# Kronecker experts: first and second up products interleaved, middle products in a ring of four groups, norms of the chunk behind on ScalarE

## Chip, cores and metric

The kernel runs on one core of a Trainium2 chip. The metric is the device time of one execution in microseconds (us). Engines: TensorE (PE; its weight loads are listed as PEld), VectorE (DVE), ScalarE (ACT), GpSimd (POOL), SyncE (SP, which issues the DMAs here).

## What is computed

Six layers over x of 4 x 1024 x 256, each followed by a layer norm. The change lies in the last, a mixture of Kronecker experts. Each row of 1024 numbers (four tokens) is a 32 x 32 matrix `xs`:

```python
def kmoe(x_flat, W_router, A, B, scale, bias, d_in1, d_in2, d_out1, d_out2, top_k):
    logits = x_flat @ W_router.T
    vals, idx = jax.lax.top_k(logits, top_k)
    probs = jax.nn.softmax(vals, axis=-1)
    xs = x_flat.reshape(-1, d_in1, d_in2)
    Ag = A[idx]
    Bg = B[idx]
    Y = jnp.einsum('nkoi,nij,nkpj->nkop', Ag, xs, Bg)
    out = jnp.einsum('nkop,nk->nop', Y, probs).reshape(-1, d_out1 * d_out2)
    return out * scale + bias
...
    h = kmoe(x_flat, W_up, A_up, B_up, scale_up, bias_up, D1, D2, F1, F2, TOP_K)
    h = jax.nn.gelu(h, approximate=False)
    y = kmoe(h, W_down, A_down, B_down, scale_down, bias_down, F1, F2, D1, D2, TOP_K)
...
x = _layernorm(x + _L1_ffn_ref(x, L1_ffn_W_up, ...), axis=-1)
```

There are 64 experts, two per row, 32 x 32 to 64 x 64 (up) and back (down).

## The kernel before

The last layer runs in four chunks of 256 rows, taken as 128 pairs (a pair is two rows on the two halves of the 128 partitions). Each engine has its own program, written out by hand; semaphores order them. A chunk has these stages on TensorE, in this order: `gather_up` (the second table's rows for the chosen experts, by matmuls with one-hot columns), `up`, `route_down` (the down router, line 2221, and the choice of experts), `gather_down` twice (the tables of the down experts, line 2261), `down` (two products in turn, lines 2283 and 2300), the first `gather_up` of the next chunk, `turn_back` (adds the result to the residual in `zc`).

The stage `up(c)` has two products. The **first products** (line 2195): 16 groups of eight pairs, eight matmuls a group, from `xb` (the tokens, spread out) and `g1`, into two banks of the PSUM tile `ring`. DVE (line 2514) and ACT (line 2385) each copy one half of a group into the **middle** products `mid`, which lie in `g3`, the tile `Z`, with room for all 16 groups. The **second products** (line 2208): eight doubles (two groups each) of 32 matmuls from `g2` (tile `XT`) and `mid`, again into banks of `ring`. DVE reads each bank with scale and bias into `ht` (line 2524, two per double), ACT applies Gelu in place (line 2392). `ht` lies in `xb`, whose tokens are used up once all first products are done: so every first product comes before every second one. The router reads `ht`; GpSimd copies it into `h` (line 2117) for the down stage.

`ring` has six banks. A group of first products takes two of them, three groups in turn (`first_bank`); a double takes two, three in turn (`second_bank`).

Two more things run inside `up(c)` when c > 0: the layer norm of the chunk behind. DVE computes the variance after the third copy, ACT the square root after its fifth copy (`root`, a table load for Sqrt, then one back to Gelu with a dummy activation), DVE scale and shift (`rstd`, `shift`) after the eighth copy and eight norms (line 2598), one after each of the last eight copies. SP's program waits for the eighth norm, then stores the chunk's output (line 2086), loads the residual of the next chunk (line 2066) and the down table `b_down` (line 2076).

A float32 matmul leaves two matmul records and two weight-load records in the trace.

Of the kernel before, what the change touches and what calls it, by code (L numbers as in the profile page):

```python
# [1945 lines left out]
def kronecker_experts(nc, a, weights, landed, LOADS, first, turned, tokens, kept_x, kept_xt, spilled, SPILLS, ident, out):  # L1946
# [11 lines left out]
    with ExitStack() as ctx:  # L1958
# [12 lines left out]
        y = m.sb("y_s", [P, 2, W1, W1])  # L1971
        up_raw = y[:, 0, :, :].rearrange("p t n -> p (t n)")[:, 0:CH]
# [41 lines left out]
        up_kept, up_turned = m.sem("up_kept_k"), m.sem("up_turned_k")  # L2014
        slices_ready, pe_passed = m.sem("slices_ready_k"), m.sem("pe_passed_k")
# [120 lines left out]
        def _(pe):  # L2136
# [44 lines left out]
            def up(c):  # L2181
                pe.wait_ge(xb_made, PARTS * K2 * (c + 1))
                pe.wait_ge(kept_act, (c * GATHERS + 2 * JOBS) // 2 + 2)
                pe.wait_ge(kept_dve, (c * GATHERS + 2 * JOBS) // 2 + 2)
                if c:
                    pe.wait_ge(y_kept, c * GROUPS // 4)
                for g in range(GROUPS):
                    if g >= 3:
                        pe.wait_ge(mid_act, c * GROUPS + g - 2)
                        pe.wait_ge(mid_dve, c * GROUPS + g - 2)  # L2190
                    for i in range(G // 2):
                        pair = g * G + 2 * i
                        for r2 in range(2):
                            half = slice(r2 * W2, (r2 + 1) * W2)
                            mm = pe.matmul(ring[:, first_bank(g) + r2, i * P:(i + 1) * P],  # L2195
                                           xb[half, pair:pair + 2, :].rearrange("p n x -> p (n x)"),
                                           g1[half, pair:pair + 2, :].rearrange("p n f -> p (n f)"), start=True, stop=True)
                    mm.then_inc(s1_ready, 1)
                for d in range(DOUBLES):
                    pe.wait_ge(mid_act, c * GROUPS + min(d + 14, GROUPS))  # L2200
                    pe.wait_ge(mid_dve, c * GROUPS + min(d + 14, GROUPS))
                    if d >= 3:
                        pe.wait_ge(biased, c * GROUPS + 2 * (d - 2))
                    for i in range(G):
                        for o in range(2):
                            for r2 in range(2):
                                at, unit = o * W2, r2 * W2 + d * G + i
                                mm = pe.matmul(ring[r2 * W2:(r2 + 1) * W2, second_bank(d, o), i * W2:(i + 1) * W2],  # L2208
                                               g2[at:at + W2, unit, :], mid[at:at + W2, unit, :], start=True, stop=True)
                            if i == G - 1:  # L2210
                                mm.then_inc(s2_ready, 1)

# [136 lines left out]
        def mid_of(g):  # L2349
            return mid[:, :, :].rearrange("p (r m) f -> p r m f", r=2)[:, :, g * G // 2:(g + 1) * G // 2, :]  # L2350
# [5 lines left out]
        def _(act):  # L2356
# [10 lines left out]
            def gather(c, phase):  # L2367
# [14 lines left out]
            def up(c):  # L2382
                for g in range(GROUPS):
                    act.wait_ge(s1_ready, c * GROUPS + g + 1)
                    act.copy(mid_of(g)[W2:P, :, :, :], first_of(g)[W2:P, 1, :, :, :]).then_inc(mid_act, 1)  # L2385
                    if g == 4:
                        if c:
                            root(c - 1)
                        act.activation(warm[:, :], eps[:, :], ACT.Gelu)  # L2389
# [65 lines left out]
        def _(dve):  # L2455
# [42 lines left out]
            def gather(c, phase):  # L2498
                if c == 0 and phase == 1:
                    dve.wait_ge(spilled, 16 * SPILLS)  # L2500
                for i in range(1, JOBS, 2):
# [9 lines left out]
            def up(c):  # L2511
                for g in range(GROUPS):
                    dve.wait_ge(s1_ready, c * GROUPS + g + 1)
                    dve.tensor_copy(mid_of(g)[0:W2, :, :, :], first_of(g)[0:W2, 0, :, :, :]).then_inc(mid_dve, 1)
                    if c and g == 2:
                        variance()
                    if c and g == 7:
                        scale_and_shift(c - 1)
                    if c and g >= 8:
                        norm(g - 8)  # L2520
                for d in range(DOUBLES):
                    for o in range(2):
                        dve.wait_ge(s2_ready, c * GROUPS + 2 * d + o + 1)
                        dve.scalar_tensor_tensor(ht[:, :, 2 * d * G:2 * (d + 1) * G].rearrange("p f (n o) -> p o f n", o=2)[:, o, :, :],  # L2524
                                                 ring[:, second_bank(d, o), :].rearrange("p (n f) -> p f n", n=G),
                                                 scale_u[:, 0:1], bias_u[:, :].unsqueeze(2).to_broadcast([P, W2, G]),
                                                 ALU.mult, ALU.add).then_inc(biased, 1)

# [63 lines left out]
            def scale_and_shift(c):  # L2592
                dve.wait_ge(std_ready, c + 1)
                chain.link(dve.reciprocal(rstd[:, :], std[:, :]))
                chain.link(dve.scalar_tensor_tensor(shift[:, :], total[:, :], -0.5, rstd[:, :], ALU.mult, ALU.mult))
# [39 lines left out]
            scale_and_shift(CHUNKS - 1)  # L2635
            for t in range(TILES):
# [160 lines left out]
```

## Time and profile before

| | us |
|---|---|
| median of 3 runs | 2463.2 (2460.3 to 2465.25) |
| the profiled execution, its own time | 2464.4 |
| its span on the core | 2462.6 |
| PE busy | 2265.3 (92%) |
| DVE busy | 1811.2 (74%) |
| ACT busy | 1363.4 (55%) |
| POOL busy | 334.3 (14%) |

The span is the profiled execution from first to last instruction on the core; the own time is what the same execution took by the device's clock. Busy times are sums over instructions; matmuls overlap, so a busy PE can still be short of its peak rate. A wait is listed with the instruction that ended it; "issue" means that the engine waited for nothing that the profile shows.

### The profile page before, as it was taken

The numbers are of one execution on the slowest core, as the hardware profiler recorded it, in microseconds if no ns is written. First come the engines' busy times: TensorE is split into PE (matmuls) and PEld (weight loads), VectorE is DVE, ScalarE is ACT, GpSimd is POOL, SyncE is SP. The second block draws the span as 40 slices with busy tenths as digits, with TensorE's granted clock in tenths as the row PEclk, the third lists the DMA queues.
The fourth block names the chain that finished last, engine by engine and source line by source line (L and its number), as shares of the span: only waits on it lengthen the run. The fifth ranks groups of instructions, "written<-read, shape, count | busy, mean of one in ns | idle before, by whom it ended". The sixth has DMA issues, their size and how long they took to land. (4 is left out here: it accounts for less than half of the span.)

```text
span 2462.6 us, 51518 instructions
## 1 busy us (share of the span) xinstructions
PE 2265.3 (92%) x21558; PEld 1330.8 (54%) x21558; DVE 1811.2 (74%) x2985; ACT 1363.4 (55%) x2318; POOL 334.3 (14%) x191
## 2 busy tenths in 40 slices
PE   7999999999999888799999999987998888897977
PEld 4532222222222266367777777775664467777765
DVE  1888888888888157399989999993577856757565
ACT  4477777777777847265555455554222344545443
POOL 3400000000000001300000000000302354443430
PEclk9999999999999999899999999998999999999998
DMA  7453223223220020100000000001001321212110
GB/s 185 128 85 46 27 35 44 27 37 43 27 27 1 1 65 21 34 1 1 1 1 1 1 1 1 1 1 40 1 1 70 127 67 37 53 39 53 45 46 19
DMA packets 83699, 88.67 MB, mean 36 GB/s; under 512 B 18947, under 2 KB 67750, under 8 KB 82342
## 3 DMA queue, kind: packets, MB, share of 16 engines
q1 hardware_dynamic: 83494, 85.79, 16.4%
q8 instruction: 147, 2.41, 0.4%
q14 instruction: 58, 0.48, 0.1%
HBM read 60.19 MB, written 25.17 MB: 35 GB/s over the span
## 5 line engine op out<-in xcount | busy, mean ns | idle before, releaser
L420 DVE TENSOR_REDUCE top<-scores 128x1 f32<-128x1024 f32 x512 | 602.7, 1218 | 108.3 <-PE scores L256 108.2
L403 ACT ACTIVATE XT<-front 128x512 f32<-128x512 f32 x1024 | 552.8, 600 | 153.2 <-PE front L267 140.7
L267 PE MATMUL front<-qs,ks 99*128 99x512 bf16 x1024 | 347.9, 384 | 8.7 <-ACT XT L403 4.6
L256 PE MATMUL scores<-ks,qs 96*128 96x512 bf16 x1024 | 342.7, 382 | 4.9 <-DVE top L420 4.9
L267 PEld LDWEIGHTS front<-qs,ks 99*128 99x128 bf16 x1024 | 97.7, 97 | 324.7 <-ACT XT L403 237.8
L1010 ACT ACTIVATE act_t<-pw_e 128x1024 f32<-128x1024 f32 x32 | 32.8, 1026 | 234.7 <-PE pw_e L920 234.7
L1090 DVE SCALAR_TENSOR_TENSOR both<-both,picks,expd 128x1024 f32<-128x1024 f32 x128 | 162.3, 1280 | 0.0
L256 PEld LDWEIGHTS scores<-ks,qs 96*128 96x128 bf16 x1024 | 100.3, 98 | 100.5 <-DVE top L420 12.5
L1083 DVE TENSOR_TENSOR both<-sim 128x1024 f32<-128x1024 f32 x128 | 150.6, 1219 | 0.0
L981 ACT ACTIVATE expd<-both,shift 128x1024 f32<-128x1024 f32 x128 | 138.2, 1141 | 4.2 <-DVE both L1083 3.7
L784 POOL TENSOR_SCALAR X<-X,rstd_t,shift_t 128x256 f32<-128x256 f32 x32 | 17.4, 559 | 846.8 <-DVE shift_t L690 846.8
L898 PE MATMUL pg<-XT,spare 128*128 128x512 f32 x256 | 123.6, 606 | 9.2 <-DVE early L1029 9.2
L276 PE MATMUL front<-XT 128*32 128x512 f32 x960 | 127.9, 605 | 0.0
L2106 POOL TENSOR_SCALAR xb<-hot_d,own_k 128x1024 f32<-128x1024 f32 x28 | 106.9, 3819 | 119.2 <-DMA hot_d<-kept_xt 117.7
L898 PE MATMUL pu<-XT,spare 128*128 128x512 f32 x256 | 121.5, 597 | 0.0
L920 PEld LDWEIGHTS pw_e<-XT,spare 128*128 128x128 f32 x1024 | 119.4, 192 | 2.1 <-issue 0.5
L920 PE MATMUL pw_e<-XT,spare 128*128 128x128 f32 x1024 | 119.5, 275 | 0.0
L1285 POOL TENSOR_TENSOR X<-X,Z 128x1024 f32<-128x1024 f32 x8 | 18.5, 2348 | 742.8 <-ACT Z L1567 742.8
L938 PE MATMUL po_m<-spare,early 128*128 128x256 f32 x512 | 119.2, 387 | 0.0
L945 PE MATMUL po_m<-up,weighted 128*128 128x256 f32 x512 | 115.8, 379 | 0.0
L945 PEld LDWEIGHTS po_m<-up,weighted 128*128 128x128 f32 x512 | 97.2, 190 | 25.1 <-issue 12.7
L938 PEld LDWEIGHTS po_m<-spare,early 128*128 128x128 f32 x512 | 97.1, 195 | 12.6
(334 smaller groups left out, 3869.0 us busy)
## 6 DMA issues: line engine op xcount, KB each, us to landing
qs<-q_parts SPq DMA_DIRECT2D x96, 128.0 KB, 6.7
ks<-k_parts SPq DMA_DIRECT2D x96, 128.0 KB, 7.3
hot_d<-kept_xt SPq DMA_DIRECT2D x112, 64.0 KB, 2.1
q_parts<-spare SPq DMA_DIRECT2D x16, 384.0 KB, 3.0
k_parts<-spare SPq DMA_DIRECT2D x16, 384.0 KB, 2.9
X<-in_x SPq DMA_DIRECT2D x8, 512.0 KB, 9.0
kept_x<-Z SPq DMA_DIRECT2D x4, 1024.0 KB, 3.9
kept_xt<-XT SPq DMA_DIRECT2D x8, 512.0 KB, 3.5
```

The costliest lines, as they stand in the source:

```text
L256: mm = pe.matmul(scores[:, slot, half * CH:(half + 1) * CH], qs[0:STACK, u % SLOTS, h, q * P:(q + 1) * P], ks[0:STACK, u % SLOTS, h, half ...
L267: pe.matmul(scores_t[:, n % BANKS, :], ks[0:ROWS, u % SLOTS, h, kb * P:(kb + 1) * P], qs[0:ROWS, u % SLOTS, h, qh * CH:(qh + 1) * CH], sta ...
L276: mm = pe.matmul(acc[h * 32:(h + 1) * 32, :], v_of(u // NG * KB + kb, (u % NG * HG + h) * (HD + 1), 2 * HD), probs[:, t % DEPTH, h, :], st ...
L403: act.activation(probs[:, t % DEPTH, h, :], scores_t[:, n % BANKS, :], ACT.Exp, scale=float(HD) ** -0.5).then_inc(probs_ready, 1)
L420: dve.tensor_reduce(top[:, n % TOPS:n % TOPS + 1], scores[:, slot, :], AX.X, ALU.max).then_inc(job_read, 1)
L898: mm = pe.matmul(dst[:, :], w[:, k, f * P:(f + 1) * P], XT[:, k, c * CH:(c + 1) * CH], start=(k == 0), stop=(k == DT - 1))
L920: mm = pe.matmul(pw[:, e, :], down[:, k, e * P:(e + 1) * P], XT[:, k, j * P:(j + 1) * P], start=(k == 0), stop=(k == DT - 1))
L938: mm = pe.matmul(po[:, 0:D], h[:, c % DEPTH, f, t * P:(t + 1) * P], wd[:, f, :], start=(f == 0), stop=False)
L945: mm = pe.matmul(po[:, 0:D], weighted[:, e, :], up[:, e, :], start=False, stop=(e == ET - 1))
L981: act.activation(expd[:, head, :], both[:, head, :], ACT.Exp, bias=shift[:, k % KEPT, head:head + 1]).then_inc(exp_ready, 1)
L1083: dve.tensor_tensor(both[:, head, :].rearrange("p (x y) -> p x y", x=NX), xk.unsqueeze(2).to_broadcast([P, NX, NK]), yk.unsqueeze(1).to_br ...
L1090: dve.scalar_tensor_tensor(both[:, head, :], both[:, head, :], picks[:, j % KEPT, head, TOPK - 1:TOPK], expd[:, head, :], ALU.is_ge, ALU.m ...
```

## The change

First and second products alternate. TensorE issues four groups of first products, then for each double its second products followed by the next two groups. The middle products live in a ring of four groups (`ROOMS`) in the tile `y_s` instead of all 16 groups in `Z`. Since first products are still to come when the first results are ready, `ht` moves out of `xb` into `Z` (`g3`). First products now take turns in four banks of `ring` (two groups), second products between the two banks of `pr` and the last two of `ring`. Since a down gather writes `Z`, it waits until GpSimd has copied `ht` (`h_kept`); since `y_s` and `pr` hold the result of the chunk before, TensorE's `up` waits until that was added (`z_added`). ACT's root comes after its fourth copy. The eight norms go from DVE to ACT, one after each Gelu from the second on and two after the last; in the last chunk, which has no `up` behind it, they stay on DVE.

```diff
-        mid, h = g3, g1
+        h = g1
...
-        ht = xb[:, :, :].rearrange("p n x -> p (n x)").rearrange("p (f n) -> p f n", f=W2)
+        ht = g3.rearrange("p n f -> p (n f)").rearrange("p (f n) -> p f n", f=W2)
...
+        mid = y[:, :, :, :].rearrange("p r t n -> p (r t n)").rearrange("p (g r m f) -> p g r m f", g=ROOMS, r=2, f=W2)
...
         def first_bank(g):
-            return g % (RING // 2) * 2
-
-        def second_bank(d, o):
-            return (d + 1) % (RING // 2) * 2 + o
+            return g % 2 * 2
+
+        def second_bank(d):
+            return pr if d % 2 else ring[:, ROOMS:RING, :]
...
-                for g in range(GROUPS):
-                    if g >= 3:
-                        pe.wait_ge(mid_act, c * GROUPS + g - 2)
-                        pe.wait_ge(mid_dve, c * GROUPS + g - 2)
+                if c:
+                    pe.wait_ge(z_added, c * 4)
+
+                def first_products(g):
+                    if g >= 2:
+                        pe.wait_ge(mid_act, c * GROUPS + g - 1)
+                        pe.wait_ge(mid_dve, c * GROUPS + g - 1)
...
-                for d in range(DOUBLES):
-                    pe.wait_ge(mid_act, c * GROUPS + min(d + 14, GROUPS))
-                    pe.wait_ge(mid_dve, c * GROUPS + min(d + 14, GROUPS))
-                    if d >= 3:
-                        pe.wait_ge(biased, c * GROUPS + 2 * (d - 2))
+                def second_products(d):
+                    pe.wait_ge(mid_act, c * GROUPS + 2 * d + 2)
+                    pe.wait_ge(mid_dve, c * GROUPS + 2 * d + 2)
+                    if d >= 2:
+                        pe.wait_ge(biased, c * GROUPS + 2 * (d - 1))
...
+                for g in range(ROOMS):
+                    first_products(g)
+                for d in range(DOUBLES):
+                    second_products(d)
+                    if d < DOUBLES - 2:
+                        first_products(2 * d + 4)
+                        first_products(2 * d + 5)
...
+                if phase == 2:
+                    act.wait_ge(h_kept, 4 * (c + 1))
...
+                for g in range(ROOMS):
+                    keep_mid(g)
+                if c:
+                    root(c - 1)
+                act.activation(warm[:, :], eps[:, :], ACT.Gelu)
                 for d in range(DOUBLES):
+                    if d < DOUBLES - 2:
+                        keep_mid(2 * d + 4)
+                        keep_mid(2 * d + 5)
                     act.wait_ge(biased, c * GROUPS + 2 * d + 2)
                     act.activation(ht[:, :, 2 * d * G:2 * (d + 1) * G], ht[:, :, 2 * d * G:2 * (d + 1) * G], ACT.Gelu
                                    ).then_inc(h_ready, 1)
+                    if c and d:
+                        norm(c - 1, d - 1)
+                if c:
+                    norm(c - 1, TILES - 1)
+
+            def norm(c, t):
+                if t == 0:
+                    act.wait_ge(shift_ready, c + 1)
+                act.activation(zc[:, t, :], zc[:, t, :], ACT.Identity, bias=shift[:, t:t + 1], scale=rstd[:, t:t + 1]
+                               ).then_inc(normed, 1)
...
+                keep_mid(0)
+                keep_mid(1)
+                if c:
+                    variance()
+                keep_mid(2)
+                keep_mid(3)
                 for d in range(DOUBLES):
...
+                    if c and d == 0:
+                        scale_and_shift(c - 1)
+                    if d < DOUBLES - 2:
+                        keep_mid(2 * d + 4)
+                        keep_mid(2 * d + 5)
```

TensorE's order from the last gather of the up tables to the router, before (a row is a run of one kind, tile written, tiles read, shape, count; line 2195 is the first products, 2208 the second, 2221 the router, 2154 and 2228 the choice of experts):

```order
L2195 MATMUL ring_s<-X,xb 128x128 x128
L2208 MATMUL ring_s<-Z,XT 64x64 x256
L2221 MATMUL ring_s<-xb,rd 64x128 x128
L2154 MATMUL ring_s<-ident,hot_u 128x128 x4
L2228 MATMUL pr_s<-ident,logit_sb 128x128
```

and after (the first products are line 2200, the second 2215, the router 2236):

```order
L2200 MATMUL ring_s<-X,xb 128x128 x32
L2215 MATMUL ring_s<-y_s,XT 64x64 x32
L2200 MATMUL ring_s<-X,xb 128x128 x16
L2215 MATMUL pr_s<-y_s,XT 64x64 x32
L2200 MATMUL ring_s<-X,xb 128x128 x16
L2215 MATMUL ring_s<-y_s,XT 64x64 x32
```

Of 128 matmuls of the first products, 32 stand ahead of the first double; the other 96 go in between the doubles, 16 at a time, six times.

ACT's order in the up stage of a chunk behind the first, before (line 2385 copies, 2431 is the root, 2389 the return to Gelu, 2392 Gelu):

```order
L2385 COPY Z<-ring_s 64x2x256 x5
L2431 ACT_TABLE_LOAD
L2431 ACTIVATE std_s<-var_s,eps_s 128x8
L2389 ACT_TABLE_LOAD
L2389 ACTIVATE warm_s<-eps_s 128x1
L2385 COPY Z<-ring_s 64x2x256 x11
L2392 ACTIVATE xb<-xb 128x64x16 x8
```

and after (2402 copies, 2463 the root, 2408 the return, 2414 Gelu, 2424 the norms):

```order
L2402 COPY y_s<-ring_s 64x512 x4
L2463 ACT_TABLE_LOAD
L2463 ACTIVATE std_s<-var_s,eps_s 128x8
L2408 ACT_TABLE_LOAD
L2408 ACTIVATE warm_s<-eps_s 128x1
L2402 COPY y_s<-ring_s 64x512 x2
L2414 ACTIVATE Z<-Z 128x64x16
L2402 COPY y_s<-ring_s 64x512 x2
L2414 ACTIVATE Z<-Z 128x64x16
L2424 ACTIVATE zc<-zc,shift_s,rstd_s 128x256
```

The root moved up by one copy, the Gelus stand between the copies, and the norms, which were DVE's, stand behind the Gelus. No table load was added.

## Rows read from the trace of the kernel before

**Rows 1.** Windows, first product to router: us, busy by engine, clock, DMA share, GB/s.
```profile
2009.86:2040.23 30.37, 23.22 (x769) 22.36 (x769) 22.98 (x33) 19.11 (x27) 10.18 (x3) 0.97 0.07 21
2121.78:2156.56 34.78, 25.68 (x768) 24.72 (x768) 25.78 (x54) 20.68 (x29) 11.09 (x3) 0.90 0.32 78
2236.83:2270.24 33.41, 23.28 (x768) 22.47 (x768) 25.63 (x51) 20.68 (x29) 11.08 (x3) 1.00 0.33 81
2352.33:2385.51 33.18, 23.27 (x768) 22.41 (x769) 24.39 (x48) 20.69 (x29) 11.19 (x3) 0.96 0.35 80
```

**Rows 2.** Timeline of PE, chunk 0: start, us, engine, line, count, idle before and releaser.
```profile
2009.86 14.93 PE L2195 MATMUL ring_s<-X,xb 64*128 64x128 f32 x256 [0.99 <-DVE XT L2505]
2024.71 3.36 PE L2208 MATMUL ring_s<-Z,XT 64*64 64x64 f32 x210
2029.22 2.09 PE L2208 MATMUL ring_s<-Z,XT 64*64 64x64 f32 x127 [1.14 <-issue]
2032.96 2.09 PE L2208 MATMUL ring_s<-Z,XT 64*64 64x64 f32 x127 [1.66 <-issue]
```

**Rows 3.** Timeline of PE, chunk 1.
```profile
2130.90 7.42 PE L2195 MATMUL ring_s<-X,xb 64*128 64x128 f32 x128 [1.71 <-ACT Z L2385]
2138.25 2.21 PE L2208 MATMUL ring_s<-Z,XT 64*64 64x64 f32 x135
2141.16 2.09 PE L2208 MATMUL ring_s<-Z,XT 64*64 64x64 f32 x127 [0.70 <-issue]
2146.60 2.95 PE L2208 MATMUL ring_s<-Z,XT 64*64 64x64 f32 x127 [3.35 <-issue]
```

**Rows 4.** Timeline of PE, chunk 3.
```profile
2377.86 2.09 PE L2208 MATMUL ring_s<-Z,XT 64*64 64x64 f32 x127 [2.46 <-issue]
2382.42 0.57 PE L2208 MATMUL ring_s<-Z,XT 64*64 64x64 f32 x21 [2.47 <-issue]
```

**Rows 5.** DMA queue, kind: packets, MB, share of 16 engines.
```profile
q8 instruction: 147, 2.41, 0.4%
```

**Rows 6.** Timeline of DVE and ACT, chunk 0: copies, biased reads, Gelu.
```profile
2011.06 0.68 DVE L2514 COPY Z<-ring_s 64x512 f32<-64x512 f32 x1 [1.35 <-PE ring_s L2195]
2011.95 0.58 ACT L2385 COPY Z<-ring_s 64x512 f32<-64x512 f32 x1 [0.26 <-PE ring_s L2195]
2025.91 4.04 DVE L2524 SCALAR_TENSOR_TENSOR xb<-ring_s,scale_u,bias_u 128x512 f32<-128x512 f32 x6 [0.40 <-PE ring_s L2208]
2039.12 1.06 ACT L2392 ACTIVATE xb<-xb 128x1024 f32<-128x1024 f32 x1 [1.39 <-DVE xb L2524]
```

**Rows 7.** Timeline of ACT, chunk 1: root's table load and the next copies.
```profile
2127.15 1.28 ACT L2431 ACT_TABLE_LOAD   x1
2130.27 1.55 ACT L2385 COPY Z<-ring_s 64x512 f32<-64x512 f32 x3
```

**Rows 8.** ACT's groups by line: busy us, mean ns, idle before.
```profile
L1886 ACT ACTIVATE Z<-Z,shift_f,rstd_f 128x256 f32<-128x256 f32 x32 | 16.6, 591 | 23.7 <-DVE shift_f L1863 23.7
```

**Rows 9.** Timeline of PE, down stage of chunk 0, where two shapes alternate.
```profile
2075.53 1.16 PE L2283 MATMUL ring_s<-Z,X 64*128 64x128 f32 x16
2076.62 0.65 PE L2300 MATMUL ring_s<-tb_s,XT 128*32 128x64 f32 x32
2077.20 1.16 PE L2283 MATMUL ring_s<-Z,X 64*128 64x128 f32 x16
```

**Rows 10.** Timeline, chunk 1: SP's store and table load, PE's second down gather.
```profile
2139.66 3.05 SPq L2086 DMA_DIRECT2D out<-zc  x4
2149.68 0.42 SPq L2076 DMA_DIRECT2D up_table<-in_b_down  x1
2177.83 7.09 PE L2261 MATMUL ring_s<-ohd,up_table 64*64 64x256 f32 x128
```

**Rows 11.** Windows over chunk 2's router, in two halves; columns as in rows 1.
```profile
2270.20:2274.60 4.40, 4.36 (x99) 4.36 (x103) 4.40 (x6) 1.49 (x2) 3.75 (x1) 0.61 0.03 8
2274.60:2279.00 4.40, 4.40 (x168) 4.28 (x160) 0.51 (x2) 0.00 (x0) 0.00 (x0) 1.00 0.02 4
```

More of the change, by code:

```diff
@@ L2198, in up @@
                     mm.then_inc(s1_ready, 1)
-                for d in range(DOUBLES):
-                    pe.wait_ge(mid_act, c * GROUPS + min(d + 14, GROUPS))
-                    pe.wait_ge(mid_dve, c * GROUPS + min(d + 14, GROUPS))
-                    if d >= 3:
-                        pe.wait_ge(biased, c * GROUPS + 2 * (d - 2))
+                def second_products(d):
[3 more added lines that the diff above has]
+                        pe.wait_ge(biased, c * GROUPS + 2 * (d - 1))
                     for i in range(G):
+                        g, m = 2 * d + i // 4, i % 4
                         for o in range(2):
                             for r2 in range(2):
-                                at, unit = o * W2, r2 * W2 + d * G + i
-                                mm = pe.matmul(ring[r2 * W2:(r2 + 1) * W2, second_bank(d, o), i * W2:(i + 1) * W2],
-                                               g2[at:at + W2, unit, :], mid[at:at + W2, unit, :], start=True, stop=True)
+                                half, unit = slice(o * W2, (o + 1) * W2), r2 * W2 + d * G + i
+                                mm = pe.matmul(second_bank(d)[r2 * W2:(r2 + 1) * W2, o, i * W2:(i + 1) * W2],
+                                               g2[half, unit, :], mid[half, g % ROOMS, r2, m, :], start=True, stop=True)
                             if i == G - 1:
                                 mm.then_inc(s2_ready, 1)
+                for g in range(ROOMS):
[5 more added lines that the diff above has]
+                        first_products(2 * d + 5)
             def route_down(c):
@@ L2349, in mid_of @@
         def mid_of(g):
-            return mid[:, :, :].rearrange("p (r m) f -> p r m f", r=2)[:, :, g * G // 2:(g + 1) * G // 2, :]
+            return mid[:, g % ROOMS, :, :, :]
         def middle_of(g):
@@ L2382, in up, with keep_mid @@
             def up(c):
-                for g in range(GROUPS):
+                def keep_mid(g):
                     act.wait_ge(s1_ready, c * GROUPS + g + 1)
                     act.copy(mid_of(g)[W2:P, :, :, :], first_of(g)[W2:P, 1, :, :, :]).then_inc(mid_act, 1)
[L2386 to L2389, printed above, removed]
+                for g in range(ROOMS):
[3 more added lines that the diff above has]
+                act.activation(warm[:, :], eps[:, :], ACT.Gelu)
                 for d in range(DOUBLES):
+                    if d < DOUBLES - 2:
+                        keep_mid(2 * d + 4)
+                        keep_mid(2 * d + 5)
                     act.wait_ge(biased, c * GROUPS + 2 * d + 2)
@@ L2500, in gather @@
                     dve.wait_ge(spilled, 16 * SPILLS)
+                if phase == 2:
+                    dve.wait_ge(h_kept, 4 * (c + 1))
                 for i in range(1, JOBS, 2):
@@ L2511, in up, with keep_mid @@
             def up(c):
-                for g in range(GROUPS):
+                def keep_mid(g):
                     dve.wait_ge(s1_ready, c * GROUPS + g + 1)
                     dve.tensor_copy(mid_of(g)[0:W2, :, :, :], first_of(g)[0:W2, 0, :, :, :]).then_inc(mid_dve, 1)
[L2515 to L2520, printed above, removed]
+                keep_mid(0)
[4 more added lines that the diff above has]
+                keep_mid(3)
                 for d in range(DOUBLES):
@@ L2594, in scale_and_shift @@
                 chain.link(dve.reciprocal(rstd[:, :], std[:, :]))
-                chain.link(dve.scalar_tensor_tensor(shift[:, :], total[:, :], -0.5, rstd[:, :], ALU.mult, ALU.mult))
+                dve.scalar_tensor_tensor(shift[:, :], total[:, :], -0.5, rstd[:, :], ALU.mult, ALU.mult).then_inc(shift_ready, 1)
             def norm(t):
@@ L2635, in _ @@
             scale_and_shift(CHUNKS - 1)
+            dve.wait_ge(shift_ready, CHUNKS)
             for t in range(TILES):
```

3 lines of the change are left out of this document (2 added, 1 removed).

## Prediction

> **What bounds the kernel now.** I read the page first: TensorE (PE) is busy 92% of the span, so a change that only moves VectorE (DVE) or ScalarE (ACT) work must be judged by what TensorE waits for where the change lies. That is the up stage of the last layer, once in each of four chunks. I cut the trace there, from the first matmul of the first products to the first matmul of the down router [rows 1]: 30.37, 34.78, 33.41 and 33.18 us, 131.7 us in all. In those windows TensorE is busy for only 23.2 to 25.7 us, DVE for 23.0 to 25.8 and ACT for 19.1 to 20.7. No engine fills the stage, so the loss is in the order.
>
> Then TensorE alone, in order of time. In chunk 0 the first products run without a gap: 256 records in 14.93 us [rows 2]. The second products do not. They come in bursts of 127 records (2.09 us) whose starts are 3.74 us apart, and the gaps are put down to "issue", to nothing that any engine did [rows 2]. With each matmul goes one weight load [rows 1], so a burst is 254 instructions. The DMA queue q8 carries instructions in 147 packets of 2.41 MB, 16.4 KB each [rows 5], which over 254 is 64.5 bytes an instruction. I infer that one packet is one burst: TensorE drains a block of some 256 instructions faster than the next arrives. The distance is 3.74 us with little else on the DMA engines, but 5.44 us in chunk 1 [rows 3] and 4.56 in chunk 3 [rows 4], where the output and the next residual are being moved. The first products take 7.42 us for such a block [rows 3], so they never wait for one. The Trainium skill ("Runtime: NRT & Kernel Launch", section "Instruction fetch mechanics") also has blocks of 256 instructions, but says that fetching them is hidden behind the rate of issue; here the measured gaps decide against the second half of that.
>
> The second loss is in chunks 1 to 3. The Sqrt for the chunk behind and the return to Gelu hold ACT for 3.12 us in the middle of the first products [rows 7], and TensorE stands for 1.71 us waiting for ACT's copy [rows 3].
>
> **The change, part by part.** Per chunk the work on TensorE is the same: 16 groups of first products (F) and eight doubles of second products (S). An F group costs 0.89 us: the copies of the first group start at 2011.06 (DVE's) and those of the second at 2011.95 (ACT's), each released by TensorE [rows 6]. An S double is 64 records, at 2.09 us for 127 that is 1.05 us [rows 2]. What changes is that an S stands after every two F. So 64 records are followed by 32 slow ones, and a block of 256 instructions then lasts at least 256/192 x 2.83 = 3.77 us, about the 3.74 at which blocks arrive. The gaps lose their cause.
>
> *Alternating.* Against it stands a price. Between the last F of a run and the first S the trace shows 0.2 us: 2130.90 plus eight groups is 2138.04, and S starts at 2138.25 [rows 3]. In the down stage, where two shapes alternate already, a group of the same shape as F takes 1.09 us to the next start rather than 0.89 [rows 9], again 0.2. So 0.2 for F to S. No row shows S to F: between 0 and the same 0.2. In the down stage the group of the other shape is followed at once, 0.58 us after its start, with no wait named [rows 9]; I take 0.05. Today there is one F-S change a chunk, then seven, and six back: 6 x 0.25 = 1.5 us a chunk, 6 us in all, between 4.8 and 9.6.
> The Trainium skill ("TensorEngine Tiling (Array Packing)", section "Key Properties") says that a change of tiling mode drains TensorE. F uses 64-row by 128-column tiles and S 64 by 64, so by it every change drains, both ways, and by the 0.2 of the row this adds 13 - 1 = 12 changes x 0.2 x 4 = 9.6 us, 3.6 above my sum. The trace agrees for F to S and not for the way back.
>
> *The walk of one chunk.* F now has two rooms instead of three. DVE's copy starts 1.20 us after the F [rows 2, 6], takes 0.68 [rows 6], and with 0.1 us to release TensorE the third F starts at 1.98 instead of 1.78; the fourth ends at 3.76. S0: + 0.2 + 1.05 = 5.01. Then six rounds F F S of 0.05 + 1.78 + 0.2 + 1.05 = 3.08 us: 23.49. S7 needs no change. The end hangs on DVE: its biased reads start 0.15 us after a double's end (2025.91 against 2024.71 + 1.05) and take 4.04/6 = 0.67 us each [rows 6], four of them behind S6 (2.69), then Gelu 1.06 [rows 6] and 0.1 for two hand-overs: 23.49 + 0.15 + 2.69 + 1.16 = 27.49 us.
> Does the round hold on the others? DVE has two copies and two biased reads, 2 x 0.68 + 2 x 0.67 = 2.70 us; ACT two copies and a Gelu, 2 x 0.58 + 1.06 = 2.22 [rows 6]. Both lie under 3.08, with little to spare. The block of instructions then lasts 256/192 x 3.08 = 4.11 us, over 3.74.
>
> *Norms on ACT.* A norm with bias and scale on ACT, 128x256, costs 0.59 us elsewhere in this kernel [rows 8]. That makes 2.81 us a round, still under 3.08. One stands between the last two Gelus: Gelu 6 ends at 26.10, the norm at 26.69, where DVE would have let Gelu 7 start at 26.38: + 0.31. Two more run behind the last Gelu, beside the router's matmuls.
>
> *The root.* It now stands behind ACT's fourth copy, which ends at 2.87 (the fourth F's start) + 1.20 + 0.58 = 4.65. With 3.12 that is 7.77; the fifth copy ends at 8.35, and the F that needs its room starts at 8.45 instead of behind S1 at 8.14: + 0.31, where TensorE stood for 1.71 before. DVE's own part (variance after two copies, scale and shift after S0) fits in its idle time.
>
> Chunk 0 is then 27.49 and the others 27.49 + 0.62 = 28.11 us: 2.9 + 6.7 + 5.3 + 5.1 = 19.9 us less.
>
> *What moves with it.* The output store waits for the last norm, so it leaves 1.2 us after the router has started, where today it runs under the second products [rows 3, 10]. The up stage is thereby free of transfers, and the router is not. The router is also 256 records and 256 loads, two blocks in about 8.8 us [rows 11], 4.4 us a block. At 4.56 us that costs 0.3, at 5.44 about 2; I take 0.6 in each of three chunks: + 1.8, between 0 and 6. Behind the store on SP's queue stand the next residual and the table b_down. b_down is issued 10.0 us after the store [rows 10], so 11.2 us after the router's start, and the second gather asks for it 21.3 us after it (2177.83 against the end of window two in [rows 1]). That leaves 10 us to land in: no cost.
> The new waits cost nothing: GpSimd copies the hidden products off while the router's matmuls and the choice of experts run, before a down gather writes where they lay; without that cover a late copy would cost its lateness one for one. And the sums of the chunk before were added before this chunk's gathers ended.
>
> Sum: - 19.9 + 1.8 = - 18.1 us against the profiled execution's own 2464.4, which lies 1.2 above the median of 2463.2: 2446.3 and 2445.1. I forecast **2446**.
>
> **The rivals.**
> *The blocks of instructions still set the pace.* For it: without alternation costs the demand (3.77) only just meets the supply (3.74), and F F S is uneven. Against it: 4.11 us a block by my round, and no large transfer under the stage any more. At 4.56 us a block, a round is 192/256 x 4.56 = 3.42 us, 0.34 x 6 = 2 us more a chunk, and S7's run and the unevenness up to 1 more: 8 to 12 us, 2454 to 2458. Chance 0.13.
> *The clock holds.* The router starts today at a mean granted clock of 0.61 for 4.4 us, and runs 168 records in the next 4.4 at 1.00 [rows 11]: TensorE had stood in gaps ahead of it and fell to the lower level, 1.2 GHz. With TensorE busy right up to the end of S7, and only 3 us of waiting then, it might stay at 2.4 GHz; but it has fallen behind waits no longer than the gaps of [rows 2] and the router's own. At full rate it needs 256/168 x 4.4 = 6.7 us, but two blocks need 7.5, so 1.3 us less a chunk, 5 us: 2441; and with alternation free 2436. Chance 0.15.
> *The gaps belong to the second products themselves.* If the three gaps of chunk 0's second products, 1.14 and two of 1.66, 4.5 us [rows 2], are not a matter of supply, they come along: 27.5 + 4.5 = 32.0 and 32.6 us, 1.6 more and 2.2, 0.8, 0.6 less; with the router's 1.8 nothing is left, 2464. Against it: the bursts are all 127 long and match the packets. Chance 0.05.
> *Slower: alternation costs more.* Without its price the sum is - 18.1 - 6 = - 24.1 us. 48 added changes eat that at 0.5 us each. At 0.6 the time is 2464.4 - 24.1 + 28.8 = 2469. Rows show 0.2 and 0.05 [rows 3, 9], but none shows S followed by F. Chance 0.04.
>
> **How the numbers follow.** My own case has 0.63, with 2441 to 2452 (alternation 1.2 less or 3.6 more, router 1.8 less or 4 more). The range reaches to the clock's case below and into the fetch case above: 2436 to 2455. No change (within 0.2%, about 5 us, which is what a measurement here can tell) is the case of the gaps that stay and the top of the fetch case, 0.06; slower 0.04; faster 0.90.
>
> **What the new profile should show.** Between first F and router 27 to 29 us in every chunk. TensorE in rounds of about 3.1 us, without "issue" gaps over 1 us. ACT's three-microsecond root with at most half a microsecond of TensorE's idle time behind it. The output store beside the router, and the router's time between 8.8 and 11 us. If rounds come at 3.4 us or more with "issue" gaps, the blocks still bind; with gaps at each change of shape, the alternation; with TensorE waiting for DVE or ACT copies, I have undercounted the hand-overs, since 2.70 and 2.81 stand close under 3.08.

## The result and the profile after

| | before | after |
|---|---|---|
| median, runs side by side | 2464.2 us (2460.3 to 2471.9, 4 runs) | 2437.2 us (2434.5 to 2441.2, 4 runs) |
| ratio | | 0.988, interval 0.9862 to 0.9898 |
| profiled execution: own time, span | 2464.4, 2462.6 | 2439.0, 2436.9 |
| first product of the layer | 2009.9 | 2004.1 |
| four up windows | 131.7 | 111.4 |
| from each router's start to the next chunk or the end, four together | 321.0 | 321.4 |

The change brought 27 us, not the 18 forecast. Faster was right; 2437.2 lies at the edge of the range, and the ratio, 0.988 of 2463.2, lies below it.

The four windows from the first product to the router, columns as in [rows 1]:

```profile
2004.11:2031.65 27.54, 24.57 (x768) 23.04 (x769) 22.68 (x33) 19.28 (x27) 10.82 (x3) 1.00 0.08 23
2111.99:2139.95 27.96, 24.64 (x769) 23.04 (x769) 23.70 (x41) 23.60 (x35) 10.95 (x3) 1.00 0.02 4
2223.96:2251.91 27.95, 24.64 (x768) 23.04 (x768) 23.68 (x41) 23.61 (x35) 10.95 (x3) 0.99 0.01 4
2333.91:2361.86 27.95, 24.77 (x768) 23.16 (x768) 22.43 (x40) 23.60 (x35) 10.95 (x3) 1.00 0.01 4
```

Where [rows 1] has four different lengths, these are 27.54 and three times 27.95. The DMA share of chunks 1 to 3 fell from a third to 0.02: the store has left the stage. TensorE's timeline, chunk 0 (to set beside [rows 2]):

```profile
2009.22 2.06 PE L2200 MATMUL ring_s<-X,xb 64*128 64x128 f32 x32
2011.20 1.16 PE L2215 MATMUL pr_s<-y_s,XT 64*64 64x64 f32 x64
2012.29 2.06 PE L2200 MATMUL ring_s<-X,xb 64*128 64x128 f32 x32
...
2027.57 1.11 PE L2215 MATMUL pr_s<-y_s,XT 64*64 64x64 f32 x64
2031.65 8.88 PE L2236 MATMUL ring_s<-Z,rd 64*64 64x128 f32 x256 [2.97 <-ACT Z L2414]
```

A round is 3.07 us (2009.22 to 2012.29), and no "issue" gap is left. Two F groups take 1.98 us up to the S, an S double 1.09 up to the next F. In chunk 1, TensorE behind the root, and ACT's root and next copies (beside [rows 3, 7]):

```profile
2119.08 1.16 PE L2215 MATMUL pr_s<-y_s,XT 64*64 64x64 f32 x64
2120.47 2.06 PE L2200 MATMUL ring_s<-X,xb 64*128 64x128 f32 x32 [0.23 <-ACT y_s L2402]
...
2139.95 7.22 PE L2236 MATMUL ring_s<-Z,rd 64*64 64x128 f32 x256 [3.09 <-ACT Z L2414]
```

```profile
2116.71 1.28 ACT L2463 ACT_TABLE_LOAD   x1
...
2119.84 1.07 ACT L2402 COPY y_s<-ring_s 64x512 f32<-64x512 f32 x2
...
2124.14 0.59 ACT L2424 ACTIVATE zc<-zc,shift_s,rstd_s 128x256 f32<-128x256 f32 x1
```

The F behind the root stands 0.23 us where it stood 1.71. The routers took 8.88, 7.22, 10.12 and 7.34 us, 33.6 together, against 36.8 before. Their first stretches (columns as in [rows 1]; before in [rows 11]):

```profile
2031.65:2036.10 4.45, 4.45 (x101) 4.45 (x105) 4.45 (x4) 1.45 (x2) 4.18 (x2) 0.62 0.02 6
2139.95:2143.50 3.55, 3.55 (x129) 3.55 (x133) 3.55 (x3) 2.42 (x4) 3.42 (x2) 1.00 0.44 94
2251.90:2257.00 5.10, 5.09 (x96) 5.09 (x100) 5.10 (x7) 2.43 (x4) 4.08 (x2) 0.50 0.58 131
2361.86:2365.50 3.64, 3.64 (x132) 3.64 (x136) 0.00 (x0) 2.42 (x4) 3.51 (x2) 1.00 0.45 97
```

The clock decides the router: at a granted 1.00 (2.4 GHz) 129 records go through in 3.55 us with the store running beside them (DMA share 0.44), at 0.50 (1.2 GHz) 96 in 5.10. The store is issued 0.96 us behind the router's start, where the forecast had 1.2, and an "issue" gap of 1.99 us stands in chunk 1's down stage; that the store causes it is not shown. SP's queue, then TensorE (beside [rows 10, 9]):

```profile
2140.91 3.05 SPq L2088 DMA_DIRECT2D out<-zc  x4
...
2150.01 0.43 SPq L2078 DMA_DIRECT2D up_table<-in_b_down  x1
```

```profile
2176.24 1.07 PE L2315 MATMUL ring_s<-tb_s,XT 128*32 128x64 f32 x29 [1.99 <-issue]
```

In these two profiles the up stage gave 20.3 us (19.9 forecast) and the rest of the layer took back 0.4. Another 5.8 us are the earlier start of the layer, in code that the change doesn't touch. Taken alone, that would say that the forecast had the mechanism and the difference came from elsewhere. The experiments ask whether one profile of before is enough to say so.

### The profile page after: what moved, and what is told of

The parts are those of the page before. It is cut to its first block and busy times, and to the rows that moved or that the text cites. A ratio compares the mean times of both kernels' runs of the same rounds, so it can differ in the third digit from the quotient of the medians.

```text
span 2436.9 us, 51527 instructions
## 1 busy us (share of the span) xinstructions
PE 2261.8 (93%) x21558; PEld 1325.8 (54%) x21558; DVE 1801.8 (74%) x2961; ACT 1373.9 (56%) x2342; POOL 335.1 (14%) x191
## 5 line engine op out<-in xcount | busy, mean ns | idle before, releaser
L1010 ACT ACTIVATE act_t<-pw_e 128x1024 f32<-128x1024 f32 x32 | 32.8, 1027 | 233.8 <-PE pw_e L920 233.8
```

## The experiments

Theory: the old second products wait for blocks of 256 instructions; a block's way is lengthened by transfers, by different amounts from execution to execution; the first profile of before was a short draw in the up stage and a late one ahead of it. Rivals: the gaps belong to the second products themselves; or the up stage is as in [rows 1], and the difference comes from faster code ahead of the layer.

### The two kernels again

The changed kernel a second time, and the kernel before with one semaphore more that nothing uses:

```diff
         up_kept, up_turned = m.sem("up_kept_k"), m.sem("up_turned_k")
+        shift_ready = m.sem("shift_ready_k")
```

> The changed kernel once more, unaltered, in more rounds. Theory A (the change acts only in the four up windows and right behind them; what the first comparison shows beyond 20 us is spread of executions in the 2000 us ahead of the last layer): ratio 0.991 to 0.993, up windows again 27.5 and 27.9 to 28.0 us, and the start of the first window anywhere between 2003 and 2011 us. Theory B (the change also makes code ahead of the layer faster): ratio 0.987 to 0.989 and the first window again starts near 2004 us, where the kernel before starts near 2010.

> The kernel before with one more semaphore that nobody uses, as the changed kernel has one more. Theory A: ratio 0.999 to 1.001, the four up windows as before (30.4, 34.8, 33.4, 33.2 within 0.7 us each), the start of the first window between 2003 and 2011 us. Theory B, if the numbering of semaphores is what speeds the code ahead: 0.996 to 0.998 and a first window that starts near 2004.

The changed kernel: 2436.8 us (2433.7 to 2442.4), ratio 0.9881 (0.9862 to 0.9901); up windows 27.54, 27.96, 27.96, 27.95. With one more semaphore the old kernel is the same: 2465.5, ratio 0.9991 (0.9979 to 1.0004). Its profile shows the point. Windows of chunks 1 to 3, columns as in [rows 1]:

```profile
2113.54:2146.56 33.02, 23.22 (x768) 22.36 (x768) 25.53 (x49) 20.67 (x29) 10.94 (x3) 1.00 0.33 82
2231.41:2270.88 39.47, 25.08 (x769) 24.05 (x769) 25.82 (x54) 20.66 (x29) 11.14 (x3) 0.86 0.28 69
2352.74:2389.63 36.89, 24.84 (x769) 23.93 (x769) 24.58 (x48) 20.68 (x29) 11.10 (x3) 0.90 0.32 74
```

139.1 us with chunk 0's 29.74, with an unchanged median; the 0.7 us within which the expectation wanted each window are missed by far. TensorE in chunk 2, and SP's queue beside it:

```profile
2253.16 2.11 PE L2209 MATMUL ring_s<-Z,XT 64*64 64x64 f32 x127 [1.83 <-issue]
2258.26 2.69 PE L2209 MATMUL ring_s<-Z,XT 64*64 64x64 f32 x127 [2.98 <-issue]
2266.10 2.20 PE L2209 MATMUL ring_s<-Z,XT 64*64 64x64 f32 x72 [5.16 <-issue]
```

```profile
2249.30 3.07 SPq L2087 DMA_DIRECT2D out<-zc  x4
2256.11 2.06 SPq L2067 DMA_DIRECT2D zc<-kept_x  x4
2258.21 0.42 SPq L2077 DMA_DIRECT2D up_table<-in_b_down  x1
```

Bursts of 127 as in [rows 2], but 5.10 and 7.84 us apart while the store, the residual and b_down are under way. Is that this build, or any execution?

### The kernel before, unaltered, twice more

> The kernel before, unaltered, profiled a second time. Theory (its gaps differ from execution to execution, and the first profile showed a lucky draw of them): the four up windows sum to 133 to 142 us rather than 131.7, with the difference in the gaps of second products that run beside the store, the residual or b_down; the layer starts at 2000 to 2008 rather than 2009.9. Rival (the first profile was typical and the 139.1 with one more semaphore belongs to that build): sum 130 to 133, start 2009 to 2011.

> The same a third time. Theory: sum of the up windows 133 to 142 us and another set of gaps than in the second profile, chunk 0 (nothing moving beside it) within 0.7 us of 30.4 in all three. Rival: sum 130 to 133 again.

2461.7 and 2457.7 us. The windows of the second profile, then chunks 2 and 3 of the third:

```profile
2000.28:2030.87 30.59, 23.23 (x769) 22.36 (x769) 22.98 (x33) 19.07 (x27) 10.40 (x3) 0.97 0.07 20
2111.91:2146.15 34.24, 24.10 (x769) 23.19 (x769) 25.70 (x53) 20.65 (x29) 11.03 (x3) 0.93 0.33 79
2229.25:2264.94 35.69, 25.77 (x769) 24.86 (x769) 25.81 (x54) 20.66 (x29) 11.08 (x3) 0.85 0.31 76
2346.54:2382.48 35.94, 23.61 (x769) 22.70 (x769) 24.48 (x48) 20.65 (x29) 11.09 (x3) 0.93 0.31 76
```

```profile
2228.78:2262.29 33.51, 24.62 (x769) 23.82 (x769) 25.73 (x49) 20.67 (x29) 10.98 (x3) 0.95 0.32 81
2342.54:2378.54 36.00, 24.54 (x769) 23.63 (x769) 24.58 (x48) 20.67 (x29) 11.15 (x3) 0.92 0.32 76
```

Sums 136.5 and 132.8 (the second narrowly under the 133 expected). Chunk 0, with nothing moving beside it, is 29.7 to 30.6 in all four profiles; chunk 2 goes from 33.4 to 39.5. And the layer starts at 2000.3 and 1999.6, not at 2009.9. So the first profile was the shortest of four in the up stage and the latest ahead of it. Against the mean of the four it started 6.8 us late and made up 5.3 behind that, so its own time hinted at neither. This also settles the changed kernel's repeat: its ratio of 0.988 is the value of Theory B, but B's cause falls, as the unaltered kernel starts its layer as early.

The trace times each packet of q8 too, and with these the gaps can be followed one by one. In chunk 0 of the first profile packets of 16,384 bytes end at 2027.74, 2031.72 and 2035.46, and the bursts behind the three gaps start 1.2 to 1.5 us later. In the four profiles of before it is so for all 48 waits of over 0.3 us in the second products: each is put down to "issue", and each ends 1.2 to 1.7 us behind the end of a packet. In the longest, 5.16 us, the packet itself took 1.07 us, no longer than in chunk 0; but it began 7.59 us behind the start of the last one, where in chunk 0 they begin 3.5 to 4.2 us apart. So what grew is the time before the packet's start, not the packet's own; what holds the start is not shown.

### The old order without transfers under it

SP holds the store, and what is queued behind it, until the up stage is over:

```diff
                 sp.wait_ge(normed, (c + 1) * TILES)
+                if c + 1 < CHUNKS:
+                    sp.wait_ge(h_ready, (c + 2) * DOUBLES)
```

> The old order, with SP holding the output store (and so the next residual and b_down behind it) until all eight Gelus of the next chunk's up stage are done. Supply theory (second products wait for blocks of instructions, and transfers lengthen a block's way): without transfers under it the up stage of chunks 1 to 3 has its bursts of 127 records 3.4 to 3.9 us apart, no issue gap over 2 us, windows of 31 to 33 us (30.4 of chunk 0, plus 1.7 for the root), against 33 to 39 in executions of the kernel before; the router, which then has the store beside it, pays 0 to 3 us a chunk. Time 2452 to 2462, ratio 0.994 to 0.999. Rival (the transfers have nothing to do with it, the gaps vary by themselves): windows as before, with gaps of 3 us and more, ratio 1.000.

2457.0 us (2453.2 to 2457.5), ratio 0.9952 (0.9935 to 0.9968). Windows of chunks 1 to 3, and two bursts of chunk 1:

```profile
2116.27:2147.65 31.38, 23.23 (x769) 22.37 (x769) 25.53 (x49) 20.68 (x29) 9.48 (x3) 1.00 0.01 3
2227.43:2260.60 33.17, 23.44 (x768) 22.64 (x768) 25.62 (x50) 20.67 (x29) 11.13 (x3) 0.98 0.01 3
2342.82:2374.62 31.80, 23.27 (x768) 22.41 (x768) 24.49 (x48) 20.66 (x29) 9.90 (x3) 1.00 0.01 3
```

```profile
2135.38 2.09 PE L2210 MATMUL ring_s<-Z,XT 64*64 64x64 f32 x127 [0.43 <-issue]
2138.89 2.09 PE L2210 MATMUL ring_s<-Z,XT 64*64 64x64 f32 x127 [1.43 <-issue]
```

The bursts stay, 3.4 to 4.0 us apart in all chunks; gaps over 2 us go (chunk 2's window lies just above the 31 to 33 expected). 96.4 us in three chunks where the four profiles of before average 104.8: some 8 us of the old stage were transfers on the blocks' way.

### The old order with its second products in a loop

The instructions of doubles 2 to 7 are sent for once and run three times (the middle products of doubles 2 and 3 are read each time, in place of those of 4 to 7, which are left out):

```diff
-                for d in range(DOUBLES):
...
+                for d in range(2):
...
+                with pe.Fori(0, 3) as j:
+                    for d in range(2, 4):
+                        pe.wait_ge(biased, j * 4 + (c * GROUPS + 2 * (d - 1)))
+                        pe.sem_inc(pe_passed, 1)
+                        double(d)
```

> The old order, with the second products of doubles 2 to 7 run from a loop of three turns over two doubles, so that their instructions are sent for once instead of three times; banks are then the same two pairs for these doubles, and the loop reads the middle products of doubles 2 and 3 over and over (the other four doubles' products are left out, with as many matmuls of the same shape in their place). Supply theory: in the loop no issue gap of 1 to 5 us; the second products go at the pace of DVE's biased reads (two of 0.67 us a double), chunk 0's window falls from 30.4 to 27.5 to 29, the others to 29.5 to 32 with little spread; 8 to 25 us less in all, ratio 0.990 to 0.997. Rival (the gaps belong to the second products themselves, whatever feeds them): gaps and windows as before, ratio 1.000.

2449.5 us (2446.5 to 2452.6), ratio 0.9924 (0.9903 to 0.9946), windows 28.15, 30.48, 31.09, 29.92, with the store under the stage as before. TensorE in chunk 1 (beside [rows 3]):

```profile
2134.94 2.48 PE L2204 MATMUL ring_s<-Z,XT 64*64 64x64 f32 x128 [0.75 <-DVE xb L2532]
2137.93 2.48 PE L2204 MATMUL ring_s<-Z,XT 64*64 64x64 f32 x128 [0.51 <-DVE xb L2532]
2140.88 2.48 PE L2204 MATMUL ring_s<-Z,XT 64*64 64x64 f32 x128 [0.47 <-DVE xb L2532]
```

The gaps of 1 to 5 us are gone. The short waits that are left are for DVE's biased reads, but for one "issue" of 0.93 us in chunk 2, in the loop's first turn, when its instructions are still new. q8 carried 139 packets instead of 147, two fewer a chunk. As many matmuls of the same shape, with transfers beside them, and fewer instructions sent: the rival that the gaps belong to the second products falls. (Their banks changed too, to two pairs, which should add waits rather than remove them; the banks alone were not tried.)

### Each half of the norms' move

The old order with only the norms moved to ACT, then the changed kernel with the norms back on DVE, each behind the copies that follow a double's biased reads:

```diff
+                    if c and d:
+                        norm(c - 1, d - 1)
+                if c:
+                    norm(c - 1, TILES - 1)
...
-                    if c and g >= 8:
-                        norm(g - 8)
```

> The kernel before with only the norms moved to ACT, one behind each Gelu from the second on. Theory A (blocks of instructions pace the second products, and transfers lengthen a block's way): the output store then leaves behind the up stage, blocks come 3.7 to 3.8 us apart in all chunks, and up windows of chunks 1 to 3 are 32.0 to 32.8 us, 4 to 5 us less in all; chunk 0 stays at 30.4; the bursts of 127 records stay. Rival (the gaps belong to the second products): windows as before, 34.8, 33.4, 33.2, or 0.3 longer for the norm ahead of the last Gelu.

> The changed kernel with the eight norms back on DVE, one behind the copies that follow each double from the second on, the last two behind the last biased reads. Theory A1 (a norm costs DVE its 0.40 us and no more): DVE's round is 3.10 us against 3.07 of TensorE, up windows of chunks 1 to 3 28.0 to 28.8 us, ratio to before 0.991 to 0.994. Theory A2 (a norm on DVE, which reads and writes SBUF only, stands still while GpSimd copies the hidden products, as the one-hot comparisons do behind the up stage, 5.9 us for four instead of 0.9): each of the last three pairs of rounds has a copy of 3.8 us, so windows of 31 to 36 us in chunks 1 to 3 and ratio 0.995 to 1.002.

The first: 2456.0 us, ratio 0.9956 (0.9941 to 0.9972), up windows 30.28, 31.23, 33.55 and 32.85. The windows expected, 32.0 to 32.8, were missed on both sides, but the three sum to 97.6, close to the 96.4 of holding the store; the last norm now ends behind the last Gelu, so the store leaves at 2149.4 in chunk 1, 1.0 us behind the router's start. The second: 2466.1, ratio 0.9997 (0.9981 to 1.0012), as Theory A2 had it; chunk 0, which has no norms, keeps its 27.54, the others take 35.96, 36.15 and 36.34. Its chunk 1, then in that order the timelines of DVE, GpSimd and TensorE in it:

```profile
2113.28:2149.24 35.96, 26.34 (x769) 24.57 (x769) 32.55 (x51) 20.76 (x29) 11.19 (x3) 0.95 0.01 3
```

```profile
2131.96 3.94 DVE L2634 TENSOR_SCALAR zc<-zc,rstd_s,shift_s 128x256 f32<-128x256 f32 x1
...
2138.34 0.39 DVE L2634 TENSOR_SCALAR zc<-zc,rstd_s,shift_s 128x256 f32<-128x256 f32 x1
```

```profile
2132.00 3.76 POOL L2119 COPY X<-Z 128x2048 f32<-128x2048 f32 x1 [2.63 <-ACT Z L2414]
```

```profile
2137.96 3.25 PE L2200 MATMUL ring_s<-X,xb 64*128 64x128 f32 x32 [3.23 <-DVE y_s L2538]
```

A norm of 0.39 us takes 3.94 when it meets GpSimd's copy of the hidden products and ends 0.14 us behind it. In the old order these copies began at 2143.4, after the last norm; interleaving brings the first Gelus, and so the copies, forward among the norms. DVE's reads from PSUM stand beside the same copies without loss (two in 1.41 us). The Trainium skill ("SBUF — State Buffer", section "Who interferes with whom") says that DVE in its two-port mode, which a TENSOR_SCALAR can enter, and GpSimd lock each other out of a shared pair of SBUF ports for a whole instruction. The trace agrees on the lock; which of the two came first does not show in records 0.04 us apart. Two other norms of this chunk begin 1.96 and 1.07 us behind the start of a copy, take 1.98 and 2.73 us, and end 0.15 us behind the copy. So all of the gain hangs on the norms' leaving DVE, which the forecast priced at + 0.31 us and for another reason.

### Fewer changes of shape

The changed kernel in rounds of four F and two S (DVE and ACT in the same order):

```diff
-                for g in range(ROOMS):
-                    first_products(g)
-                for d in range(DOUBLES):
+                for d in range(0, DOUBLES, 2):
+                    for g in range(2 * d, 2 * d + 4):
+                        first_products(g)
                     second_products(d)
...
+                    second_products(d + 1)
```

> The changed kernel in rounds of four F and two S instead of two F and one S: four changes F to S a chunk instead of eight, three S to F instead of six. If each change costs what the changed kernel's rows show (0.20 and 0.05 us), 0.95 us a chunk is saved, up windows 26.6 to 27.2 us, 2433 to 2435 against 2437, ratio to the kernel before 0.986 to 0.987. Rival (coarser rounds make TensorE wait for copies and biased reads, or 128 quick records in a row overrun the blocks of instructions again): windows of 28 us and more with issue gaps or waits for DVE, ratio 0.989 or over.

2473.2 us (2465.4 to 2481.4), ratio 1.0021 (1.0007 to 1.0034), where the two-to-one order has 0.988: some 35 us worse. My value missed, the rival came: TensorE, then ACT, chunk 0.

```profile
2023.70 1.16 PE L2215 MATMUL ring_s<-y_s,XT 64*64 64x64 f32 x64
2024.68 1.11 PE L2215 MATMUL pr_s<-y_s,XT 64*64 64x64 f32 x64
2025.72 2.06 PE L2200 MATMUL ring_s<-X,xb 64*128 64x128 f32 x32
2029.37 2.06 PE L2200 MATMUL ring_s<-X,xb 64*128 64x128 f32 x32 [1.59 <-ACT y_s L2400]
```

```profile
2027.66 1.05 ACT L2412 ACTIVATE Z<-Z 128x1024 f32<-128x1024 f32 x1 [0.26 <-DVE Z L2557]
2028.73 1.06 ACT L2400 COPY y_s<-ring_s 64x512 f32<-64x512 f32 x2
```

ACT's copies stand behind two Gelus, and these behind DVE's four biased reads; the third F of a round waits 1.59 us for its bank. In chunks behind the first, where norms stand there too, it waits up to 2.77. The windows are 32.06, 39.04, 34.76 and 38.69. In the second and the last the granted clock also fell, to a mean of 0.87 (the F run behind the wait of 2.77 took 3.30 us instead of 2.06), so a part of these two is the clock's; the other two ran at 1.00. "Issue" gaps came back as well, but small (0.21 and twice 0.43). The two-to-one order is worth its changes of shape.

### The store behind the router

The changed kernel with b_down issued ahead of the store, and the store held until the logits are ready; the second time it was timed beside the changed kernel:

```diff
+                    sp.wait_ge(gathered, gather_number(c + 1, 1, JOBS))
+                    sp.dma_start(down_tables[1], a["b_down"]).then_inc(b_down_landed, 16)
+                    sp.wait_ge(logits_ready, c + 2)
                 sp.wait_ge(normed, (c + 1) * TILES)
```

> The changed kernel with b_down issued ahead of the output store, as soon as the second gather of the up tables is done, and the store and the next residual held until the router's logits are ready. If the store beside the router is what lengthens it, each router takes 7.2 to 8.9 us and no more than that, where the changed kernel's took 7.2 to 10.1, and 2 to 5 us are gained: 2432 to 2435 against 2437, ratio to the kernel before 0.986 to 0.987. Rival (the router's time hangs on the granted clock, not on transfers, or the transfers now lengthen the down gathers' blocks instead): sum over the four routers as before, 33 to 36 us, or the rest longer by as much, ratio 0.988 to 0.989.

> The kernel with b_down ahead of the store and the store behind the router, timed beside the changed kernel on the same chip. If the 3.5 us that its first profile shows behind the up stages (routers 31.9 against 33.6 and 36.6, the rest of the layer 317.4 against 321.2) are real, 2433 to 2435 against 2437 to 2438; if they are one draw of the gaps, the two agree within 2 us.

> The changed kernel again, in the same call as the kernel with the store behind the router. Up windows 27.5, 27.9, 27.9, 27.9 once more if nothing but TensorE's own round sets them; 2436 to 2438, ratio to the kernel before 0.987 to 0.989.

2440.1 us (ratio 0.9885, 0.9865 to 0.9905), then 2438.0 (0.9904, 0.9886 to 0.9921) beside 2436.2 (0.9895, 0.9877 to 0.9913) for the changed kernel. No gain is measured, though the routers came as expected (7.2 to 8.9 us; 31.9 and 32.1 together). In its two profiles the layer is shorter, 428.8 and 428.9 us from its first product to the end against 432.4 to 432.8 in three of the changed kernel, with the same up windows (111.4 in all five); but the layer starts at 2008.6 and 2007.0, against 2004.1, 2000.3 and 2008.2. Whether its later start belongs to it or to these two draws is open. The last router, first here and then in the changed kernel timed with it:

```profile
2360.97:2364.57 3.60, 3.60 (x132) 3.60 (x136) 0.00 (x0) 2.42 (x4) 3.47 (x2) 1.00 0.02 5
```

```profile
2362.45:2365.85 3.40, 3.40 (x64) 3.40 (x68) 0.00 (x0) 2.41 (x4) 3.27 (x2) 0.50 0.41 90
...
2369.25:2372.56 3.31, 3.31 (x124) 3.07 (x115) 0.00 (x0) 0.00 (x0) 0.00 (x0) 1.00 0.26 53
```

7.22 us against 10.11. Beside the 7.34 of the first profile of after, with the same store beside it and a clock of 1.00, the difference is the clock's.

## Why the prediction was right or wrong

Means over the profiles, four of before (the one with an unused semaphore among them) and three of after:

| | before | after | difference |
|---|---|---|---|
| layer's first product at | 2003.1 (1999.6 to 2009.9) | 2004.2 (2000.3 to 2008.2) | + 1.1 |
| four up windows | 135.0 (131.7 to 139.1) | 111.4 (111.40 to 111.42) | - 23.6 |
| routers | 38.4 (36.8 to 40.2) | 34.5 (33.6 to 35.0) | - 3.9 |
| what else | 284.6 (284.0 to 285.2) | 286.7 (286.1 to 287.8) | + 2.1 |

The layer is 25.4 us shorter. Between the medians of runs timed side by side it was 27.0, 29.4 and 25.5. "Else" holds the last chunk's end too.

*What bounds the kernel: right.* The loop takes the gaps away and leaves the matmuls; holding the store takes away the long ones alone. The inference of one block a burst stands, by the packets' own times. On the rule of the Trainium skill ("Runtime: NRT & Kernel Launch", section "Instruction fetch mechanics") the trace stays where it stood: blocks of 256, not hidden here.

*The walk: right.* 27.49 and 28.11 us forecast, 27.54 and 27.95 measured; round 3.08 and 3.07. The root costs 0.3 as said. The norm between the last Gelus costs about 0.1 rather than 0.31.

*Alternating: the round right, its split not, and that by luck.* Two F groups take 1.98 us up to S and an S double 1.09 up to F, as forecast together. But the 1.05 for a double came from a burst's 2.09 us, which hold the 0.22 of its last matmul. By single records F matmuls start 0.112 us apart and S matmuls 0.029, so a double is 0.94; in the rounds of four F and two S one double takes 0.98 up to a second one. Behind S the first F comes 0.11 us late and the second 0.10 more; behind F the first S comes 0.10 late and the next 0.05. So S to F costs 0.21, not 0.05, and F to S 0.15, not 0.20. The twelve added changes cost 2.2 us a chunk, 8.6 in four, where the sum had 6; the double, 0.11 too dear, made up for it. The Trainium skill ("TensorEngine Tiling (Array Packing)", section "Key Properties") says that a change of tiling mode drains TensorE. Against what the prediction says, the trace agrees in that both ways cost; that a drain is what costs is not shown.

*The saving, 19.9: the base was mis-sized.* This is the step that failed first. "2.9 + 6.7 + 5.3 + 5.1" subtracts the walk from the windows of one execution. The new windows repeat to 0.02 us, but the old ones depend on how transfers and blocks meet. Against their mean of 135.0 the saving is 23.6, 3.7 more. Four profiles are few: without the one with the unused semaphore the mean is 133.7 and the saving 22.3, 2.4 more. The prediction read the distance of bursts as 5.44 and 4.56 and took them as fixed; they go from 3.5 to 7.8.

*The router, + 1.8 (0 to 6): wrong sign.* The store's company was priced, with TensorE's clock and the old order's own losses there left as they were. The routers got 3.9 us shorter together. For the larger part the rival of the clock came true: of twelve new routers four ran at a mean clock of 1.00 (7.2 to 7.3 us, close to the "6.7 us, but two blocks need 7.5"), five at 0.81 or 0.82 (8.7 to 8.9) and three at 0.70 (10.1); of sixteen old ones, one at 1.00 and the rest at 0.71 to 0.82. Why the clock was granted more often is not shown. In small part the old router also waited for blocks: in the profile with the unused semaphore it ran four records in chunk 1 and then stood 1.68 us on "issue"; three such gaps in sixteen routers come to 0.8 us a profile. The other stages took back 2.1; the gap of 1.99 in the down stage belongs to this, but stands in the first profile of after alone. Together - 1.8 where + 1.8 stood: 3.6 us.

So - 18.1 becomes - 18.1 - 3.7 - 3.6 = - 25.4. The remaining 0 to 4 us to the timed 25.5 to 29.4 stay open. The four profiled spans of before average 2461.1, about 2463 as own times, and its medians went from 2461.7 to 2467.2; a still longer mean of the old windows would fill it, but these profiles do not show it. The earlier start that the first two profiles suggested is not a cause: it averages + 1.1.

*Rivals.* Fetch still sets the pace: no, no "issue" gap is left in the stage. Gaps of the second products themselves: no, by the loop. Alternation at 0.5 us: no, 0.15 and 0.21. The range was built around one execution of before.

*Not foreseen:* DVE's standstill beside GpSimd's copies, which undoes the whole gain when the norms stay on DVE.

## What to carry to other kernels

When a stage's losses are waits that nothing on the chip's engines explains, profile the old kernel more than once before subtracting: a gap that depends on transfers is a distribution, and one profile can be its short end while its total looks ordinary. Where unrolled short matmuls run faster than their instructions arrive, mix them with longer ones or loop them, and keep transfers away from that stretch. When an interleaving brings one engine's work forward, look at what it will now run beside: a DVE operation within SBUF can stand for the whole of a GpSimd copy.

## What the hardware showed that was not expected

- Bursts of 127 matmuls and their 127 weight loads start 3.4 to 4.0 us apart with the store held, and up to 7.84 with store, residual and table load under way. Each burst starts 1.2 to 1.7 us behind the end of a 16,384-byte packet of instructions.
- Alternating the two shapes of matmul costs both ways: 0.15 us from F to S, 0.21 back.
- The same norm of 128x256 on DVE took 0.39 us alone and 3.94 beside a GpSimd copy of 3.76; the same operation on ACT takes 0.59 and is not touched.
- Behind the same idle of 3.0 us, TensorE's granted clock in the router was 1.00 in some executions and 0.50 to 0.62 in others.
